# Handing one decay of a tanh recurrence to GpSimd, and part of x*B to ScalarE

## The diff under test

The parts become 184, 184 and 144 columns. From the second chunk on GpSimd makes the decay of the last part into a tile of its own in SBUF (`g2`), once all tanhs of the step before are done; VectorE keeps two decays and all three sums. x*B of the next chunk is made state by state for all 16 steps: ScalarE makes the first 20 states, one product of 128 columns between its second and third tanh of a step (two in every third step), and GpSimd the other 44, in 15 groups of at most three states (384 columns), one behind each of its decays except a chunk's first. VectorE waits for all of a chunk's x*B at the chunk's start. GpSimd makes the first chunk's x*B whole, one step at a time, and the second chunk's groups right behind it; in the first chunk VectorE makes all three decays. ScalarE copies the chunk's x into place instead of GpSimd. A is spread over the batches once instead of twice, and some semaphores are merged.

```diff
@@ -20,8 +20,10 @@

 NS = 64

-PARTED = [(NS * j // 3 * NB, NS * (j + 1) // 3 * NB) for j in range(3)]
+PARTED = [(0, 23 * NB), (23 * NB, 46 * NB), (46 * NB, NS * NB)]
 NPT = len(PARTED)
+NZD = NPT - 1
+NA = 20
 HEADS = 16
 HD = P // HEADS
 NE0, NX0 = 8, 10
...
@@ -330,23 +330,27 @@
     x, mod, ones = keep["x"], keep["mod"], keep["ones"]
     A, Bm, Dv, xp, gate = scan["A"], scan["Bm"], scan["Dv"], scan["xp"], scan["gate"]
     hist, diagC, woT, bo = scan["hist"], scan["diagC"], scan["woT"], scan["bo"]
-    XB_STEPS = 2
+    GRP_S = 3
+    GROUPS = [(lo, min(lo + GRP_S, NS)) for lo in range(NA, NS, GRP_S)]
+    NG = len(GROUPS)
...
+        g2 = sb("g2", [P, OWN[1] - OWN[0]])
...
@@ -391,8 +395,11 @@

             def body(c, par, first):
                 for u in range(U):
-                    if u % XB_STEPS == 0:
-                        dve.wait_ge(xb_ready, U // XB_STEPS * c + u // XB_STEPS + 1)
+                    if first:
+                        dve.wait_ge(xb_ready, u + 1)
+                    elif u == 0:
+                        dve.wait_ge(xb_ready, U + NG * c)
+                        dve.wait_ge(xb_act, NA * c)
                     prev = hist[:, par, u - 1, :] if u else hist[:, 1 - par, U - 1, :]
...
@@ -400,19 +407,26 @@
                         lo, hi = PARTED[j]
                         if not (first and u == 0):
                             dve.wait_ge(h_done, NPT * step + j + 1 - NPT)
-                        v.tensor_tensor(g[:, lo:hi], prev[:, lo:hi], Ap[:, lo:hi], ALU.mult).then_inc(decayed, 1)
+                        if j == NZD:
+                            v.tensor_tensor(g2[:, :], prev[:, lo:hi], Ap[:, lo:hi], ALU.mult).then_inc(g2_ready, 1)
+                        else:
+                            v.tensor_tensor(g[:, lo:hi], prev[:, lo:hi], Ap[:, lo:hi], ALU.mult).then_inc(decayed, 1)

                     def feed(j):
                         lo, hi = PARTED[j]
-                        dve.wait_ge(decayed, NPT * step + j + 1)
-                        v.tensor_tensor(zp[j][:, 0:hi - lo], g[:, lo:hi], xb[:, par, u, lo:hi], ALU.add)\
-                         .then_inc(z_ready, 1)
+                        if j == NZD:
+                            dve.wait_ge(g2_ready, step + 1)
+                        else:
+                            dve.wait_ge(decayed, NZD * step + j + 1)
+                        v.tensor_tensor(zp[j][:, 0:hi - lo], g2[:, :] if j == NZD else g[:, lo:hi],
+                                        xb[:, par, u, lo:hi], ALU.add).then_inc(z_ready, 1)


                     decay(0)
                     decay(1)
+                    if first:
+                        decay(2)
                     feed(0)
-                    decay(2)
                     feed(1)
                     feed(2)
                     if not first and u == OUT_AT:
...
             v.memset(nought[:, :], 0.0).then_inc(nought_set, 1)
-            chain = Chain(dve, v_chain)
-            chain(v.tensor_copy(Ap[:, :], A[:, :]))
+            chain = Chain(dve, v_chain, scan["chained"])
+            chain(v.tensor_copy(Ap[:, :].rearrange("p (s b) -> p s b", b=NB),
+                                A[:, :].unsqueeze(2).to_broadcast([P, NS, NB])))
...
@@ -432,17 +447,44 @@

         @block.scalar
         def _(act):
-            def body(c, par, first):
+            def ahead(c, par):
+
+                if not (isinstance(c, int) and c == 0):
+                    act.wait_ge(xb_ready, U + NG * (c - 1))
+                nc.scalar.copy(xc[:, 1 - par, :], xp_chunk(c + 1)).then_inc(xc_ready, 1)
+
+            def shared_xb(c, par, s):
+
+                nc.scalar.activation(xb[:, 1 - par, :, s * NB:(s + 1) * NB], xc[:, 1 - par, :].rearrange("p (u b) -> p u b", b=NB),
+                                     ACT.Copy, scale=Bm[:, s:s + 1]).then_inc(xb_act, 1)
+
+            def body(c, par, last):
+                made = 0
                 for u in range(U):
                     step = c * U + u
                     for j, (lo, hi) in enumerate(PARTED):
                         act.wait_ge(z_ready, NPT * step + j + 1)
                         if u == 0 and j == 0 and not (isinstance(c, int) and c < 2):
                             act.wait_ge(y_ready, c - 1)
-                        nc.scalar.activation(hist[:, par, u, lo:hi], zp[j][:, 0:hi - lo], ACT.Tanh)\
-                          .then_inc(h_done, 1)
-
-            chunks(act, body, 2)
+                        nc.scalar.activation(hist[:, par, u, lo:hi], zp[j][:, 0:hi - lo], ACT.Tanh).then_inc(h_done, 1)
+                        if j == NZD - 1 and not last:
+                            if u == 0:
+                                ahead(c, par)
+                            else:
+                                if u == 1:
+                                    act.wait_ge(xc_ready, c + 2)
+                                for _ in range(2 if u % 3 == 0 else 1):
+                                    shared_xb(c, par, made)
+                                    made += 1
+                assert last or made == NA
+
+            body(0, 0, False)
+            body(1, 1, False)
+            with act.Fori(1, NC // 2 - 1) as i:
+                body(2 * i, 0, False)
+                body(2 * i + 1, 1, False)
+            body(NC - 2, 0, False)
+            body(NC - 1, 1, True)
             norm.scalar_part(act, 0, False)
         @block.gpsimd
@@ -454,31 +496,59 @@
                 nc.gpsimd.tensor_tensor(xs, xs, upd[:, par, :].unsqueeze(1).to_broadcast([P, 2, P]), ALU.add)\
                   .then_inc(x_updated, 1)

-            def chunk(c, par, slot_used):
-                if slot_used:
-                    pool.wait_ge(z_ready, NPT * U * (c - 1))
-                nc.gpsimd.tensor_copy(xc[:, par, :], xp_chunk(c)).then_inc(xc_ready, 1)
-                pool.wait_ge(xc_ready, c + 1)
-                for u in range(0, U, XB_STEPS):
-                    nc.gpsimd.tensor_tensor(
-                        xb[:, par, u:u + XB_STEPS, :].rearrange("p u (s b) -> p u s b", b=NB),
-                        xc[:, par, u * NB:(u + XB_STEPS) * NB].rearrange("p (u b) -> p u b", b=NB).unsqueeze(2)
-                        .to_broadcast([P, XB_STEPS, NS, NB]),
-                        Bm[:, :].unsqueeze(1).unsqueeze(3).to_broadcast([P, XB_STEPS, NS, NB]), ALU.mult)\
-                      .then_inc(xb_ready, 1)
-
-            chunk(0, 0, False)
-            chunk(1, 1, False)
-            chunk(2, 0, True)
-            chunk(3, 1, True)
-            update(0, 0)
-            with pool.Fori(2, NC // 2) as i:
-                chunk(2 * i, 0, True)
-                update(2 * i - 3, 1)
-                chunk(2 * i + 1, 1, True)
-                update(2 * i - 2, 0)
-            for c in range(NC - 3, NC - 1):
-                update(c, c % 2)
+            def product(out, x_cols, b_cols, u, n):
+                nc.gpsimd.tensor_tensor(out, x_cols.unsqueeze(2).to_broadcast([P, u, n, NB]),
+                                        b_cols.unsqueeze(1).unsqueeze(3).to_broadcast([P, u, n, NB]), ALU.mult)\
+                    .then_inc(xb_ready, 1)
+
+            def first_chunk():
+
+                nc.gpsimd.tensor_copy(xc[:, 0, :], xp_chunk(0)).then_inc(xc_ready, 1)
+                pool.wait_ge(xc_ready, 1)
+                for u in range(U):
+                    product(xb[:, 0, u:u + 1, :].rearrange("p u (s b) -> p u s b", b=NB),
+                            xc[:, 0, u * NB:(u + 1) * NB].unsqueeze(1), Bm[:, :], 1, NS)
+
+            def group(par, k):
+
+                lo, hi = GROUPS[k]
+                product(xb[:, par, :, lo * NB:hi * NB].rearrange("p u (s b) -> p u s b", b=NB),
+                        xc[:, par, :].rearrange("p (u b) -> p u b", b=NB), Bm[:, lo:hi], U, hi - lo)
+
+            def own_decay(c, par, u):
+
+                prev = hist[:, par, u - 1, :] if u else hist[:, 1 - par, U - 1, :]
+                pool.wait_ge(h_done, NPT * (c * U + u))
+                nc.gpsimd.tensor_tensor(g2[:, :].rearrange("p (s b) -> p s b", b=NB),
+                                        prev[:, OWN[0]:OWN[1]].rearrange("p (s b) -> p s b", b=NB),
+                                        A[:, OWN[0] // NB:NS].unsqueeze(2).to_broadcast([P, NS - OWN[0] // NB, NB]),
+                                        ALU.mult).then_inc(g2_ready, 1)
+
+            def body(c, par, updated, last):
+                for u in range(U):
+                    own_decay(c, par, u)
+                    if u == 0:
+                        if updated:
+                            update(c - 2, par)
+                    elif not last:
+                        if u == 1:
+                            pool.wait_ge(xc_ready, c + 2)
+                            pool.wait_ge(z_ready, NPT * U * c)
+                        group(1 - par, u - 1)
+
+            first_chunk()
+            pool.wait_ge(xc_ready, 2)
+            for k in range(NG):
+                group(1, k)
+            body(1, 1, False, False)
```

(48 more changed lines are left out.)

## The computation

```python
x_sub = x[:, ::2]
x_sub = x_sub * rsqrt(mean(square(x_sub), -1) + EPS) * g_norm
x_proj, gate = split(einsum('bld,ed->ble', x_sub, w_in) + b_in, 2, -1)
c_sum = Cm.sum(axis=0)
def step(h, xt):                                  # h: batch x 128 x 64
    h = tanh(h * A + xt[:, :, None] * Bm)
    return h, h @ c_sum + Dv * xt
_, ys = scan(step, zeros, swapaxes(x_proj, 0, 1))
out = einsum('bld,ed->ble', swapaxes(ys, 0, 1) * silu(gate), w_out) + b_out
out = repeat(out, 2, axis=1)
```

## Where the time went without the edit

| | |
|---|---|
| median of 3 runs | 1717.24 us (1715.15 to 1718.08) |
| the profiled execution | 1716.29 us, span 1714.5 us |
| 100 to 140 us, inside the recurrence: VectorE busy | 40.00 us of 40.00 |
| the same stretch: ScalarE busy | 23.77 us |
| the same stretch: GpSimd busy | 31.59 us |
| the whole program: VectorE, ScalarE, GpSimd busy | 77%, 56%, 35% of the span |

### One profiled run, no edit

The page is one execution under the profiler, slowest core; times in us unless marked ns, Lnnn a source line. Parts: engine busy times, 40 slices in busy tenths (PEclk is TensorE's granted clock), DMA queues, the critical chain, the costliest instruction groups (busy, mean ns, idle before and its releaser), DMA issues. The chain is left out here.

```text
span 1714.5 us, 41801 instructions
## 1 busy us (share of the span) xinstructions
PE 1430.8 (83%) x15026; PEld 981.2 (57%) x15026; DVE 1314.6 (77%) x3620; ACT 963.6 (56%) x2239; POOL 603.9 (35%) x596
## 2 busy tenths in 40 slices
PE   3277876776799479999999999999999976889990
PEld 2277866776765235555555555555555546568770
DVE  6899999999879846767666666766666668848886
ACT  7655555555423426666666666666666654337660
POOL 0776765664205425111222212011222003373445
PEclk7688888888879789999999999999999995889995
DMA  2400000000000011111111111111111000128852
GB/s 75 141 2 1 1 1 1 1 1 1 13 1 1 18 20 31 31 31 31 31 31 30 31 29 25 26 29 32 31 31 29 7 12 9 52 82 253 250 157 89
DMA packets 150357, 71.53 MB, mean 42 GB/s; under 512 B 95234, under 2 KB 135700, under 8 KB 150164
## 3 DMA queue, kind: packets, MB, share of 16 engines
q1 hardware_dynamic: 143316, 60.42, 15.8%
q0 software_dynamic: 4096, 8.40, 1.6%
q10 hardware_dynamic: 2752, 0.26, 0.1%
HBM read 38.11 MB, written 18.35 MB: 33 GB/s over the span
## 5 line engine op out<-in xcount | busy, mean ns | idle before, releaser
L1430 DVE TENSOR_REDUCE ntop<-score 128x1 f32<-128x512 f32 x512 | 318.1, 684 | 252.3 <-PE score L1309 252.3
L1387 ACT ACTIVATE prob<-score,ntop 128x512 f32<-128x512 f32 x512 | 317.6, 688 | 268.9 <-DVE ntop L1430 268.9
L442 ACT ACTIVATE hist<-zp 128x168 f32<-128x168 f32 (+1 forms) x768 | 224.5, 313 | 170.9 <-DVE zp L408 170.3
L1345 PE MATMUL turned<-ident,prob 128*128 128x128 f32 x2048 | 268.5, 280 | 1.8 <-DVE probT L1371 1.8
L495 PEld LDWEIGHTS py<-hist,diagC 128*128 128x128 f32 x2048 | 262.0, 213 | 0.0
L495 PE MATMUL py<-hist,diagC 128*128 128x128 f32 x2048 | 261.8, 296 | 0.0
L1309 PE MATMUL score<-ks,qs 64*128 64x512 f32 x1024 | 255.3, 617 | 0.0
L1345 PEld LDWEIGHTS turned<-ident,prob 128*128 128x128 f32 x2048 | 219.0, 141 | 49.1 <-issue 28.1
L463 POOL TENSOR_TENSOR xb<-xc,Bm 128x1024 f32<-128x1024 f32 x128 | 244.7, 1949 | 1.3
L403 DVE TENSOR_TENSOR gp<-hist,Ap 128x168 f32<-128x168 f32 (+1 forms) x768 | 231.2, 332 | 14.6 <-POOL xb L463 14.6
L408 DVE TENSOR_TENSOR zp<-gp,xb 128x168 f32<-128x168 f32 (+1 forms) x768 | 234.9, 336 | 0.0
(11 more groups left out here) (314 smaller groups left out, 1610.2 us busy)
## 6 DMA issues: line engine op xcount, KB each, us to landing
w<-in_ew SPq DMA_DIRECT2D x46, 320.0 KB, 3.5
tb<-in_table SPq DMA_DIRECT2D x64, 127.1 KB
sorted_h<-nought SPq DMA_DIRECT2D x2, 2944.0 KB, 17.2
xs<-sorted_h SPq DMA_DIRECT2D x46, 128.0 KB
sorted_y<-ysb SPq DMA_DIRECT2D x46, 128.0 KB, 3.7
ks<-k_sb SPq DMA_DIRECT2D x32, 128.0 KB
key_q<-q_sb SPq DMA_DIRECT2D x248, 8.0 KB
rel_q<-q_sb SPq DMA_DIRECT2D x248, 8.0 KB
```

The source lines that it names most:

```text
L442: nc.scalar.activation(hist[:, par, u, lo:hi], zp[j][:, 0:hi - lo], ACT.Tanh)\
L1345: last = nc.tensor.transpose(turned_ps[BANK[e]][:, j * P:(j + 1) * P], prob[G % 2][e][:, j * P:(j + 1) * P], ident[:, :])
L1387: nc.scalar.activation(prob[G % 2][e][:, :], score_ps[r][:, :], ACT.Exp, bias=ntop[:, G % 2, e:e + 1]).then_inc(prob_ready, 1)
L1430: v.tensor_reduce(ntop[:, G % 2, e:e + 1], score_ps[r][:, :], AX.X, ALU.max, negate=True)\
```

## Expected

The prediction took VectorE to bound the stage, with a step staying near 1.47 us after the change. Steps +3 us, chunk starts +6, chunk 0 +6, last chunk -3 and start -1 made +11 us: 1728 us, range 1702 to 1755.

## On the chip

Change in run time: +3.9%.

The kernel after took 1784.63 us (median of 4 runs, 1783.33 to 1786.07) against 1717.12 us before: a ratio of 1.0393, 95% interval 1.0380 to 1.0406. That is 67.5 us slower, far outside the range of 1702 to 1755 us. The profiled execution took 1786.07 us, its span is 1784.3 us.

A forecast was written before the change was run, and what follows sets the result against it.

The forecast's parts named there:

- The loop through GpSimd, VectorE and ScalarE: Last third of a step: decay 0.49 us, sum 0.31, tanh 0.29, handing over 0.2; 1.29 us undisturbed, 1.44 to 1.48 disturbed.
- GpSimd's own work: Per step on GpSimd: decay 0.49 us plus a 384-column group of 0.73 to 1.0 us, so 1.22 to 1.49 us.
- the +3 us of the forecast: Over 224 steps: a step stays near 1.47 us, which gives about +3 us.
- ScalarE's products as the brake on the last tanh: Between second and last tanh: ScalarE's x*B products, 0.30 us each, let the last tanh start only at 1.65 us.
- The waits at the starts of the 14 later chunks: At each chunk's start VectorE waits for the last group: 0.4 us x 14, +6 us.
- Chunk 0 was to cost 6 us: Chunk 0: GpSimd's 16 x 1.0 us, then fifteen groups, end about 6 us after VectorE is through: +6 us.
- The last chunk was to gain 3 us: Last chunk: without products it gains 3 us.
- The start was to gain 1 us: Start of the kernel: gains 1 us.
- The forecast of "slower": Whole kernel: the change makes it slower, chance 0.57, against 0.30 for faster and 0.13 for same.

## Review

### Why the prediction was wrong

The forecast was 1728 us (1702 to 1755), 11 us more than before; the kernel after took 67.5 us more. The cause of the 67.5 us is the place of one operand. The changed kernel puts the part that GpSimd decays into SBUF, and x*B lies in SBUF as well. VectorE's third sum, which adds the two, then reads two SBUF operands, and it could not finish while GpSimd worked on a product: in all 210 steps with one product beside it, it ended 0.17 us behind that product, and it took 0.87 us there (the median). The other two sums, with one operand in PSUM, took 0.343 us. With A from PSUM in place of x*B as the third sum's second operand and everything else kept (the last 18 states then lack x*B), the sum took 0.309 us and the kernel 1702.84 us, 81.8 us less. Put into the kernel before by itself, with no work moved to GpSimd, the SBUF tile made the third sum 0.608 us instead of 0.340 on average and cost 71 us (1787.71 us). Whether it is GpSimd's reads or its writes of SBUF that hold the sum, these runs do not separate, as its instructions beside the sum do both.

The Trainium skill states this rule, on its page "SBUF — State Buffer", section "Who interferes with whom": a VectorE instruction with two SBUF inputs contends with a GpSimd instruction that reads SBUF; one with at most one SBUF input does not, outside the 2-port performance modes, which tensor_tensor, the instruction here, does not have. The Trainium skill's section "SBUF: two separate sides" on the same page calls the shared pair of ports an exclusive lock for a whole instruction. By that rule the traces agree on both halves: 0.85 us beside a group of 384 columns, 0.309 us with the PSUM operand. The Trainium skill's page "PSUM — Partial Sum Buffer", section "The four PSUM rules", says that GpSimd cannot touch PSUM, so its decay has to land in SBUF; no run here shows that.

Step by step:

- The loop through GpSimd, VectorE and ScalarE was forecast with 0.31 us for the third sum: this step failed. The figure came from sums that read one operand from PSUM, and no time was put for a sum held by GpSimd. In the kernel after the loop ran, in a step with two products on ScalarE, from GpSimd's decay to its next: 0.40 us to the start of the group, 0.82 for the group, 0.17 until the sum ended, 0.07 until the last tanh started, 0.28 for it, and 0.08 back to GpSimd, 1.82 us together. The forecast had 1.47 us.
- GpSimd's own work: 0.49 us was forecast for the decay and 0.435 us measured, 0.73 to 1.0 us for a group and 0.856 us measured. The sizes held, and GpSimd was idle for some 0.6 us of each step. Its instructions hurt by being under way when the sum came.
- With undisturbed sums the loop was worked out at 1.44 us a step, and 1.48 us with two products on ScalarE. The run with the PSUM operand had 1.47 us, chunk starts included, and 1.43 us inside a chunk, in a cycle of about 1.25, 1.47 and 1.55 us. That part held on average. (Over a chunk the two figures give 1.45 us; the 1.47 us and the +3 us of the forecast do not follow from them.)
- ScalarE's products as the brake on the last tanh: they were put at 0.30 us each and took 0.39 us alone, 0.68 us for two. In the kernel after the last tanh waited for the slow sum instead in most steps: it started 0.03 us behind the sum's end, and 0.07 us in some steps with two products. The brake shows in the changed kernel with the third decay given back to VectorE and PSUM (1747.64 us): 1.71 us for a step with two products, 1.48 us for one with a single product.
- The waits at the starts of the 14 later chunks were put at 0.4 us each, for GpSimd's last group. In the run with the PSUM operand they were 0.4 to 0.5 us, in the kernel after about 0.3 us, but nearly all of them ended with ScalarE's last product: at one start with the PSUM operand GpSimd's group ended at 105.07 us, ScalarE's product at 105.36 and VectorE went on at 105.45. The size was about right, the engine was not.
- Chunk 0 was to cost 6 us, as VectorE would wait for GpSimd's groups behind it. In the run with the PSUM operand it cost 5.3 us (28.53 against 23.26), but by luck: the groups ended 0.7 us before VectorE's last sum of the chunk, and what it lost was mostly in its own steps, 1.69 us, and 1.98 us with two products, against 1.45 us. In chunk 0 the change puts VectorE's third decay ahead of the first sum, where it waits for the last tanh. In the kernel after the chunk took 31.47 us: while GpSimd made products of 512 columns back to back, 1.02 to 1.09 us apart, a step took 2.11 us, two of them. Only with the third decay given back to VectorE, in its old place in chunk 0 too, did VectorE wait for the groups, 2.6 us.
- The last chunk was to gain 3 us and gained 2.9. The start was to gain 1 us; the first third sum starts at 54.28 us instead of 55.13.
- A gain that the prediction had not seen: before, five of the steps across a chunk's start took 4.3 to 4.5 us instead of 1.65, 13.5 us in all; in the kernel after, all of these steps took 2.1 to 2.2 us. It is as much as the run with the PSUM operand gains on the kernel before (13.6 us), in which its other gains and losses about cancel.

The forecast of "slower" came out by luck. Where the third sum ran as the forecast had it, with the PSUM operand, the kernel took 1702.84 us against 1716.43 us before in the same session, 0.8% less; the loss came from a wait that the forecast did not have.

### What to carry to other kernels

Before work goes from VectorE to GpSimd, write down for each VectorE instruction beside it which operands lie in SBUF: here a second one there turned a sum of 0.31 us into one of 0.87 us beside a GpSimd product. Where a tuned kernel keeps odd things in PSUM, like a constant here, ask what they avoid before carrying the durations of its instructions over to instructions with other operands. In a trace, an instruction whose length grew while its shape did not, and which ends at a fixed distance behind another engine's, is probably held by that engine, even though no wait is listed; a run that moves one operand, as here, can show it.

### What the runs showed that was not expected

- The held sum looks busy, not waiting: its record starts under GpSimd's group and lasts until 0.17 us behind it, and no idle time stands before it. VectorE's busy time rose from 1314.6 to 1390.0 us although it had 241 instructions fewer.
- GpSimd pays as well, but little: beside sums with two SBUF operands its products of 1024 columns took 2.029 us instead of 1.949 us.
- The long steps at five chunk starts of the kernel before (4.3 to 4.5 us) are those where VectorE's loop over pairs of chunks repeats (chunks 6, 8, 10, 12 and 14); at its entry, chunk 4, the step took 1.65 us. The profile puts the first of these waits down to GpSimd's x*B, but this chunk's x*B was complete at 187.58 us and VectorE stood idle from 195.61 to 198.40:

```profile
198.40 0.58 DVE L403 TENSOR_TENSOR gp<-hist,Ap 128x168 f32<-128x168 f32 x2 [2.79 <-POOL xb L463]
q14 instruction: 1, 0.01, 1.3%
```

The second line, of the DMA queues, is all that they moved in that time: one packet of 8 KB of the queue marked "instruction". There is one in each of the five waits. The long steps stayed in the kernel before with the SBUF tile (4.3 us) and, as 4.4 to 4.7 us, in the changed kernel with the decay given back. They are gone in the kernel after and in the run with the PSUM operand, where VectorE has 241 instructions fewer and, in the kernel after, no such packet moves from 211 to 494 us. Whether these packets are VectorE's and make it wait was not tried.
